# The last two output products of a state-space layer from high and low parts, and x loaded by pairs of chunks

### Which function is being tuned?

```python
def reference(x, ...):
    xn = layernorm(x)                       # x: 1 x 1024 x 512
    s = attn(xn)                            # a Mamba-2 layer, 128 heads of 64, 8 groups, state 128
    g = silu(ffn(xn))                       # silu(xn Wg') * (xn Wu') Wd', width 1376
    return x + s * g

def attn(x):                                # cut
    gate, hBC, dt = split(x @ in_proj_w.T)
    hs, B, C = split(silu(causal_conv4(hBC)))
    dt = clip(softplus(dt + dt_bias), 0, 100)
    Y = chunked_scan(hs * dt, A_log, B, C) + hs * D      # chunks of 128
    g = Y * silu(gate)                      # 1024 x 8192
    g = g * rsqrt(mean(g * g over each of 8 groups) + 1e-5)
    return (g * norm_w) @ out_proj_w.T      # 8192 -> 512
```

### What does the change do?

Four things are changed. The last two out products are made of three single-pass products each (high times high, low times high, high times low). The parts of their weights go into the rings `w_hi` and `w_lo`, free by then: ACT makes the high ones, POOL six of the eight low ones and DVE two. The parts of the gated values are made by ACT (high), POOL and DVE (low). And x is laid out in memory so that one load brings two chunks, with 4 KB in a row for each partition: four loads on the SP queue, where there were eight, four on SP's and four on ACT's.

```diff
@@ -179,7 +179,7 @@
     def dram(name, shape, kind="ExternalInput", dt=F32):
         return nc.dram_tensor(name, shape, dt, kind=kind).ap()
 
-    x = dram("x", [S, HID])
+    x = dram("x", [ST // 2, P, 2, HID])
     weights = dram("weights", [PAIRS, P, 2, 512])
     weights_out = dram("weights_out", [2, P, HT, HID])
     conv = dram("conv", [P, TILES * 5])
@@ -375,9 +379,9 @@
 
         @block.sync
         def _(sp):
-            def load_x(zs):
-                for z in zs:
-                    sp.dma_start(x_rows[z], x[z * P:(z + 1) * P, :]).then_inc(x_in[z], 16)
+            def load_x(qs):
+                for q in qs:
+                    sp.dma_start(x_pairs[q].rearrange("p (a e) -> p a e", a=2), x[q]).then_inc(x_in[q], 16)
 
             def load_weights(q):
 
@@ -390,10 +394,10 @@
                 r = q % RAW_PAIRS
                 sp.dma_start(raw[:, 2 * r:2 * r + 2, :], weights[q]).then_inc(w_in[r], 16)
 
-            load_x(range(0, ST // 2, 2))
+            load_x(range(ST // 4))
             load_weights(0)
-            load_x(range(ST // 2, ST, 2))
-            sp.wait_ge(x_in[ST - 2], 16)
+            load_x(range(ST // 4, ST // 2))
+            sp.wait_ge(x_in[ST // 2 - 1], 16)
             sp.dma_start(rows[:, :, :].rearrange("p a h -> p (a h)"),
                          head_rows.rearrange("a h -> (a h)").partition_broadcast(P)).then_inc(par_in, 16)
             sp.dma_start(cv[:, :], conv).then_inc(par_in, 16)
@@ -419,7 +423,7 @@
             sp.wait_ge(behind_set, QUADS * G)
             sp.dma_start(last_out[(G - 1) % 2], weights_out[1]).then_inc(last_out_in[1], 16)
             sp.wait_ge(mixed, G * QUADS)
-            sp.dma_start(x_own[:, :], x[OWN:S, :]).then_inc(own_in, 16)
+            sp.dma_start(x_own[:, :], x[ST // 2 - 1][:, 1, :]).then_inc(own_in, 16)
             for n2 in range(2):
                 cols = slice(n2 * HID // 2, (n2 + 1) * HID // 2)
                 sp.wait_ge(fin_dve, 6 + 2 * n2)
@@ -539,7 +543,21 @@
             mix_quad(G - 1, QUADS - 1)
             weighed_low(TILES - 2)
             gated_y(G - 1, 0)
+
+            def end_low(k):
+
+                pool.wait_ge(end_hi, k + 1)
+                pool.tensor_tensor(w_lo[:, k, :], last_out[(G - 2 + k // HT) % 2][:, k % HT, :],
+                                   w_hi[:, k, :].bitcast(F32), ALU.subtract).then_inc(end_lo, 1)
+
+            for k in range(HT):
+                end_low(k)
+            pool.wait_ge(g_hi_set, 2 * G - 1)
+            pool.tensor_tensor(g_lo[:, :, :], turned[:, :, :], g_hi[:, :, :].bitcast(F32),
+                               ALU.subtract).then_inc(g_lo_set, 1)
+            end_low(HT)
             group_rstd(G - 1)
+            end_low(HT + 1)
 
         @block.scalar
         def _(act):
@@ -552,9 +570,6 @@
 
             first_slot = [POS[w] for w in slot_weights(0)]
             second_slot = [POS[w] for w in slot_weights(1)]
-
-            for z in range(1, ST, 2):
-                act.dma_start(x_rows[z], x[z * P:(z + 1) * P, :]).then_inc(x_in[z], 16)
 
             act.wait_ge(filled, 2)
             act.activation(g_sum[:, :], power[:, 0:1], ACT.Identity).then_inc(table_set, 1)
@@ -777,9 +792,25 @@
             act.wait_ge(ht_mm, 2)
             act.activation(ff_h[:, HT_FIRST * P:FT * P], proj[0][:, 512:512 + (FT - HT_FIRST) * P], ACT.Copy,
                            scale=0.5).then_inc(ht_set, 1)
+
+            def end_high(h):
+
+                act.wait_ge(last_out_in[h], 16)
+                for i in range(HT):
+                    act.activation(w_hi[:, HT * h + i, :], last_out[(G - 2 + h) % 2][:, i, :],
+                                   ACT.Copy).then_inc(end_hi, 1)
+
+            end_high(0)
             weighed_high(TILES - 1)
+            end_high(1)
             square(G - 1, 0)
+            job_done(act, "out", G - 2, 1)
+            job_read(act, "turn", G - 1, 0)
+            act.activation(g_hi[:, :, :], turned[:, :, :], ACT.Copy).then_inc(g_hi_set, 1)
             square(G - 1, 1)
+            job_done(act, "past", G - 1, 1)
+            job_read(act, "turn", G - 1, 1)
+            act.activation(y_hi, y_diag[:, :].rearrange("p (i t) -> p i t", i=HT), ACT.Copy).then_inc(y_hi_set, 1)
             job_read(act, "gate", G - 1, 1)
             act.wait_ge(down_mm, 1)
             act.activation(gate_th[:, :], halves(proj[0], 0), ACT.Tanh, scale=0.5).then_inc(fin_act, 1)
@@ -791,7 +822,7 @@
 
             def statistics(zs):
                 for z in zs:
-                    dve.wait_ge(x_in[z], 16)
+                    dve.wait_ge(x_in[z // 2], 16)
                     dve.bn_stats(st6[:, z, :], x_rows[z]).then_inc(bn, 1)
 
             def variances(zs):
@@ -1094,6 +1125,13 @@
             read("turn", G - 1, 1)
             share(G - 2)
             sum_squares(G - 1, 1)
+            dve.wait_ge(y_hi_set, 1)
+            dve.tensor_tensor(y_lo, y_diag[:, :].rearrange("p (i t) -> p i t", i=HT), y_hi.bitcast(F32),
+                              ALU.subtract).then_inc(y_lo_set, 1)
+            for k in (HT + 2, HT + 3):
+                dve.wait_ge(end_hi, k + 1)
+                dve.tensor_tensor(w_lo[:, k, :], last_out[(G - 1) % 2][:, k - HT, :], w_hi[:, k, :].bitcast(F32),
+                                  ALU.subtract).then_inc(end_lo_dve, 1)
 
             dve.wait_ge(fin_act, 1)
             dve.scalar_tensor_tensor(out=ff_h[:, 0:HID], in0=gate_th[:, :], scalar=1.0, in1=halves(proj[0], 0),
@@ -1279,17 +1317,25 @@
                         own_product(dst[:, :], [(kind, hg, i) for i in range(HT)], lambda i: g_hi[:, i, :],
                                     lambda i: g_lo[:, i, :]).then_inc(done[b], 1)
                     else:
-                        job_read(pe, "turn", g, h)
-                        lhs = turned if h == 0 else y_diag[:, :].rearrange("p (i t) -> p i t", i=HT)
-                        pe.wait_ge(last_out_in[h], 16)
                         pe.wait_ge(flip_out, TILES)
+                        a_hi, a_lo = (y_hi, y_lo) if h else (g_hi, g_lo)
+                        made_hi, made_lo, count = (y_hi_set, y_lo_set, 1) if h else (g_hi_set, g_lo_set, 2 * G - 1)
                         for n2 in range(h + 1):
                             cols = slice(n2 * HID // (h + 1), (n2 + 1) * HID // (h + 1))
                             if h:
                                 dst = last_out_bank(n2)
-                            for i in range(HT):
-                                last = mm(dst[:, :], lhs[:, i, :], last_out[(G - 2 + h) % 2][:, i, cols], start=(i == 0),
-                                          stop=(i == HT - 1))
+                            for j, (a, t) in enumerate(((a_hi, w_hi), (a_lo, w_hi), (a_hi, w_lo))):
+                                if j == 0:
+                                    pe.wait_ge(made_hi, count)
+                                    pe.wait_ge(end_hi, HT * (h + 1))
+                                if j == 1:
+                                    pe.wait_ge(made_lo, count)
+                                if j == 2:
+                                    pe.wait_ge(end_lo, HT + 2 * h)
+                                    passed(pe, end_lo_dve, 2 * h)
+                                for i in range(HT):
+                                    last = mm(dst[:, :], a[:, i, :], t[:, HT * h + i, cols], start=(j == 0 and i == 0),
+                                              stop=(j == 2 and i == HT - 1))
                             last.then_inc(out_mm if h else done[b], 1)
 
             def hidden_turned(fs, dst):
@@ -1412,7 +1458,7 @@
         window = np.concatenate([np.zeros((first, HID), x.dtype), x[:S - first]])
         on = np.zeros((P, ST), np.float32)
         on[:, PRE - c:] = 1.0
-        cores.append({"x": window, "chunk_on": on, **shared})
+        cores.append({"x": np.ascontiguousarray(window.reshape(ST // 2, 2, P, HID).transpose(0, 2, 1, 3)), "chunk_on": on, **shared})
     return cores
 
 
```

More of the change, by code:

```diff
@@ L244, in whole @@
             return t[:, :, :].rearrange("p a b -> p (a b)")
-        x_rows = [t[:, k * 512:(k + 1) * 512] for t in (u[0], u[1], th, whole(x_dt)) for k in range(2)]
+        x_pairs = [u[0][:, :], u[1][:, :], th[:, :], whole(x_dt)]
+        x_rows = [t[:, k * 512:(k + 1) * 512] for t in x_pairs for k in range(2)]
         z_dt, dt, inv = (whole(t) for t in (mix[0], mix[1], skip))
@@ L256, in build_program @@
         x_own = seg[0]
+        y_hi, y_lo = (t[:, 0, :].rearrange("p (i t) -> p i t", i=HT) for t in (xw_hi, xw_lo))
         proj = [ctx.enter_context(nc.psum_tensor(n, [P, S], F32)) for n in ("proj0", "proj1")]
@@ L261, in build_program @@
         bank += [proj[1][:, 0:512], proj[1][:, 512:S]]
-        x_in = [sem(f"x_in{k}") for k in range(ST)]
+        x_in = [sem(f"x_in{k}") for k in range(ST // 2)]
         w_in = [sem(f"w_in{r}") for r in range(RAW_PAIRS)]
@@ L292, in build_program @@
                 "g_lo_set", "acc_set"))
```

(6 more changed lines are left out.)

### What did one profiled run look like?

The page is one execution under the profiler, slowest core; times in us unless marked ns, Lnnn a source line. Parts: engine busy times, 40 slices in busy tenths (PEclk is TensorE's granted clock), DMA queues, the critical chain, the costliest instruction groups (busy, mean ns, idle before and its releaser), DMA issues.

```text
span 737.5 us, 13067 instructions; the slowest of 8 cores (735.9 to 737.5 us)
## 1 busy us (share of the span) xinstructions
PE 727.3 (99%) x3752; PEld 609.8 (83%) x3752; DVE 629.5 (85%) x712; ACT 454.3 (62%) x704; POOL 564.9 (77%) x385
## 2 busy tenths in 40 slices
PE   7999999999999999999999999999999999999998
PEld 6778788888888888888888888888888888888874
DVE  4798999888897889888898888888898888888875
ACT  3865964658546775567646676477636676567640
POOL 2767797488984899578984899668993899658980
PEclk9999999999999999999999999999999999999999
DMA  6725344022231244122230233212340232512350
GB/s 159 211 83 204 93 137 144 29 87 87 86 143 40 79 141 167 35 86 87 87 143 30 86 127 140 79 58 85 102 157 29 87 112 89 200 41 78 112 180 21
DMA packets 20949, 76.31 MB, mean 103 GB/s; under 512 B 2704, under 2 KB 3344, under 8 KB 19600
## 3 DMA queue, kind: packets, MB, share of 16 engines
q1 hardware_dynamic: 19008, 65.98, 27.0%
q10 hardware_dynamic: 1872, 9.50, 3.6%
HBM read 75.15 MB, written 0.33 MB: 102 GB/s over the span
## 4 chain that ended last, share of the span: by engine, by line
PE 89%; DVE 3%; DMA 3%; issue 2%; ACT 1%; POOL 1%; SPq 1%; DVEq 0%; ACTq 0%; POOLq 0%
PE proj L1165 50%; PE bank L1154 12%; PE bank L1261 10%; PE flip L1320 7%; PE bank L1269 4%; PE flip L1322 2%; DMA x_dt<-x 1%; DMA raw<-weights 1%; PE bank L1165 1%; PE proj L1306 1%; PE bank L1274 1%; DVE u L1008 1%; PE proj L1261 1%; POOL w_lo L447 1%; PE proj L1291 0%
## 5 line engine op out<-in xcount | busy, mean ns | idle before, releaser
L447 POOL TENSOR_TENSOR w_lo<-raw,w_hi 128x512 fp32r<-128x512 f32 x219 | 324.0, 1507 | 47.1 <-ACT w_hi L551 47.1
L1008 DVE SCALAR_TENSOR_TENSOR u<-proj,cv,u 128x1021 f32<-128x1021 f32 (+2 forms) x216 | 276.2, 1279 | 18.3 <-ACT u L616 2.3
L486 POOL TENSOR_TENSOR xw_lo<-xw,xw_hi 128x896 fp32r<-128x896 f32 x63 | 134.6, 2136 | 81.4 <-ACT xw_hi L682 81.4
L689 ACT ACTIVATE th<-u 128x1024 f32<-128x1024 f32 x72 | 76.3, 1060 | 135.8 <-DVE u L1008 135.7
L1165 PE MATMUL proj<-xn_hi,w_lo 128*128 128x512 f32 x568 | 155.2, 395 | 1.2 <-DVE u L1008 1.2
L1165 PE MATMUL proj<-xn_hi,w_hi 128*128 128x512 f32 x568 | 152.3, 390 | 0.0
L1165 PE MATMUL proj<-xn_lo,w_hi 128*128 128x512 f32 x568 | 152.3, 390 | 0.0
L1017 DVE SCALAR_TENSOR_TENSOR u<-th,u 128x1024 f32<-128x1024 f32 x72 | 128.9, 1790 | 8.4 <-ACT th L689 8.4
L551 ACT ACTIVATE w_hi<-raw 128x512 fp32r<-128x512 f32 x225 | 125.8, 621 | 4.0 <-DVE cum_h L929 2.2
L1165 PEld LDWEIGHTS proj<-xn_lo,w_hi 128*128 128x128 f32 x568 | 106.6, 188 | 22.7
L1165 PEld LDWEIGHTS proj<-xn_hi,w_hi 128*128 128x128 f32 x568 | 106.6, 188 | 22.5
(11 more groups left out here) (191 smaller groups left out, 864.4 us busy)
## 6 DMA issues: line engine op xcount, KB each, us to landing
raw<-weights SPq DMA_DIRECT2D x115, 512.0 KB, 3.4
cum_rows<-cum_heads ACTq DMA_DIRECT2D x8, 1024.0 KB, 7.8
cum_rows<-weights_out SPq DMA_DIRECT2D x2, 1024.0 KB, 8.5
u<-weights SPq DMA_DIRECT2D x2, 512.0 KB, 5.0
u<-x SPq DMA_DIRECT2D x2, 256.0 KB, 5.8
u<-x ACTq DMA_DIRECT2D x2, 256.0 KB, 6.0
th<-weights SPq DMA_DIRECT2D x1, 512.0 KB, 3.3
th<-x ACTq DMA_DIRECT2D x1, 256.0 KB, 8.8
```

The costliest lines, as they stand in the source:

```text
L447: pool.tensor_tensor(w_lo[:, j % RING, :], raw[:, j % (2 * RAW_PAIRS), :], w_hi[:, j % RING, :].bitcast(F32), ALU.subtract).then_inc(lo_po ...
L486: pool.tensor_tensor(xw_lo[:, :, c:c + P], xw[:, t % 2, :].rearrange("p (z c) -> p z c", c=P), xw_hi[:, :, c:c + P].bitcast(F32), ALU.subt ...
L689: act.activation(th[:, :], u[n % 2][:, :], ACT.Tanh).then_inc(tanhed, 1)
L1008: dve.scalar_tensor_tensor(out=u[n % 2][:, back:S], in0=proj[n % 2][:, 0:S - back], scalar=cv[:, 5 * n + j:5 * n + j + 1], in1=u[n % 2][:, ...
```

### How long did it take before?

| What | Value |
|---|---|
| Time, median of 3 runs (lowest to highest) | 739.37 us (738.98 to 739.87) |
| The profiled execution's own time | 739.12 us |
| Its span on the slowest core, core 5 (all cores) | 737.5 us (735.9 to 737.5) |
| Granted TensorE clock, all cores | 1.000 |
| TensorE matmuls busy | 727.3 us, 99% |
| DVE busy | 629.5 us, 85% |
| POOL busy | 564.9 us, 77% |
| ACT busy | 454.3 us, 62% |
| One single-pass 128x512 matmul of high parts, mean (records overlap) | 0.390 us |
| ACT copy of 128x512 to a high part, mean | 0.621 us |
| POOL low part of 128x512, mean | 1.507 us |
| Load of 1 MB of last output weights at 712.24 us, issue to landing | 8.2 us |

### What happened to the run time?

The edit hardly moved the run time (+0.41%).

The changed kernel takes 742.37 us (median; its undisturbed runs lie between 742.08 and 742.53) where the kernel before takes 739.32 us: ratio 1.0041, 95% interval 1.0029 to 1.0052. It is slower by 3.05 us. The forecast was 740.4 us, with a range up to 741.7.

A forecast was written before the change was run, and what follows sets the result against it. The prediction took TensorE, busy 99% of the span, as the bound. From 739.4 us it added 1.6 (last turn 2.3 late less 0.7 saved in the first product) and took off 0.6 for x loads: 740.4 us, range 738.7 to 741.7.

The forecast's parts named there:

- the gain of 0.6 from the x loads: At the start: 4 KB runs and the first half of x ahead of all else give 0.6 us back (0 to 1.5).
- the last turn, 2.77 us late for 2.3: Near the end: ACT copies late-landing second weights before its square, DVE waits, and TensorE's last turn comes 2.3 us late.
- the products get cheaper by 0.7 and 0.5 us: Last two output products: single-pass matmuls save 0.7 us in the first and 0.5 us in the second.
- DVE's chain after the first product: From first output product to store: dependent DVE operations set the end, so it moves by 1.6 us, not 1.1.
- 0.65 had been counted: Before the last turn: square ends near 723.3 us, DVE's second operation for the last half starts near 723.95.
- POOL is idle, so most low parts are hidden: Near the end: POOL is idle from 718.0 us, so most low parts are hidden; no time was added for them.
- The way to a slower end that the forecast named: x no sooner, second weights later on the slowest core, ACT holding the end up by 2.2 us: 741.6 us; slower: 0.38.

### Why was the prediction wrong?

The change made the kernel 3.05 us slower (742.37 us for 739.32, ratio 1.0041, interval 1.0029 to 1.0052). The main cause: TensorE, which takes its work in order, waits 2.2 to 3.0 us for the last gated half where it waited 0.16. Two holds act side by side on that half: ACT, which copies the late-loaded second weights before the square that DVE waits for, and POOL, whose low parts slow DVE's two products from 0.68 to some 1.74 us each. With ACT's square put ahead of its copies the wait was 2.2 us on all cores, which is POOL's hold, and the kernel took 741.48 us (ratio 1.0024). With POOL's four low parts of the first weights left out, the cores whose load took 7.7 us or more still waited 2.19 to 3.52 us, which is ACT's hold, and the kernel took 742.34 us (1.0037). With both edits (four low parts that the result needs still left out) the wait was 0.16 us again and the kernel took 738.30 us, which is faster than the kernel before (0.9976). A second cost sits on top: on some cores the granted clock falls to 0.50 about the end of the wait, and that is another 1.38 us on the core that ended last.

The forecast was 740.4 us, at most 741.7. The profiled execution is 3.4 us longer than that of the kernel before, where 1.0 had been forecast. The 2.4 us between are three terms on its slowest core (core 0): the clock, which the forecast put at nothing, 1.38; the gain of 0.6 from the x loads, which did not come; and the last turn, 2.77 us late for 2.3. The clock is the largest, and it is what took the time out of the range: with the wait filled by transposes that keep the clock up the kernel took 740.78 us. The steps of the forecast:

- That the products get cheaper by 0.7 and 0.5 us was right. The twelve single-pass matmuls of the first end 2.8 us after the last down projection, and the 24 of the second come four in 0.48 us, the 0.12 us each that was estimated. Of this, 0.67 us reaches the end (11.84 us from the last turn to the last DVE operation, 12.51 before), because DVE's chain after the first product, and not TensorE, ends last; the forecast had said that as well.
- That ACT's copies wait for the load, so that the last turn comes 2.3 us late: the mechanism was right, shown by the trace and by the kernel with the square put ahead of the copies, where waits above 2.2 us vanished; the term was too small by half a microsecond. The turn came 2.77 us late: with a load of 8.5 us for 8.2 the square ended 0.15 us later than forecast, and from there to the start of DVE's second operation 0.97 us passed (0.17 to its first, 0.80 between the two) where 0.65 had been counted. In another execution of the change a load of 9.6 us made a wait of 4.06.
- That POOL is idle, so most low parts are hidden, was wrong, and here the forecast missed a mechanism. POOL was idle and its low parts are not on TensorE's path themselves. But they ran from 717.87 us beside the two products of `gate` with `e_cum` and of `y_off` with `gate`, whose operands all lie in SBUF, and those took 1.72 and 1.76 us; the addition of `proj`, a PSUM operand, at 718.62 us took 0.69 in the same POOL stretch. The Trainium skill, GPSIMD Engine Reference, section 1 "Specifications", says that POOL's SBUF interfaces are shared with VectorE, with "contention with DVE instructions in a 2-port perf mode or with two SBUF inputs"; these rows agree: the products with two SBUF inputs were slowed, the addition with one was not. That the low parts slow the products is shown by leaving them out, which brought 0.68 us back. The slower products gave the 2.2 us floor on the cores whose load was quick. As this hold ran in parallel with ACT's it added nothing on core 0, so it is not what put the forecast out; but it is why curing ACT alone gained only about 1.3 us by the ratios (1.0041 to 1.0024).
- The clock had no term at all. After waits of 2.19 to 3.00 us, cores 0, 5 and 7 fell to a granted clock of 0.50, the lower level of 1.2 GHz, for some 3 us, and needed 13.2 to 13.4 us from the last turn to the last DVE operation, where the others needed 11.84; core 2 waited 2.89 us and kept 1.00. With 18 idle transposes put into the wait all cores kept 1.00, and the time fell from 742.04 to 740.78 us on one chip. The Trainium skill, TensorE: Matmul & The Clock Gate, section "What's actually happening", has just two states, 1.2 and 2.4 GHz; the granted clock of 0.50 and 1.00 in this trace agrees.
- That the x loads give 0.6 us back was wrong: they give nothing that can be told. The last chunk of x did land some 0.4 us sooner (the load behind it is issued at 12.77 us for 13.19). But TensorE's first work hangs on the first half of x, whose second statistics started at 8.45 us for 8.23. The mean start of the last streamed output product over the cores is 698.02 us, 697.98 before, and the kernel before with the new x loads alone took 739.22 us, ratio 0.9996.

The way to a slower end that the forecast named, 741.6 us with later weights and no gain from the x loads, had both of these right; it lacked the clock, which carried the time past it. That it came out within 1 us of the measured time owes something to luck: the hold by POOL, over 2 us on every core, is in none of its terms and happened to lie in parallel with the one it had.

### What carries over to other kernels?

Work given to an idle engine is not hidden before two things are looked up in the trace: what stands behind it in that engine's own order (here a square behind a load of 8.5 us), and which operations of DVE with two SBUF operands run beside it on the path (here 2 x 1.05 us). Where two holds lie in parallel, each single cure shows little (here 1.3 and 0.3 us by the ratios, with intervals that overlap that of the change) and both together show it all (4.8 us); look at the cores one by one, as they differ in which hold ends last. And price an idle stretch of TensorE of 2 us or more at its length plus, on the slowest of eight cores, the slow clock behind it, 1.4 to 1.6 us here.

### What was unexpected of the hardware?

- After a wait of 2.19 us the granted clock fell on core 5 and on core 6 it did not, in one execution; in each of the four profiled executions with such waits left idle, two or three cores of the eight fell, and the slowest core was one of them every time. The fall can come while TensorE is at work again: on core 0 the clock was 0.78 in the last 0.76 us of the wait and 0.50 behind it, on core 5 it was still 1.00 to the end of the wait and 0.66 in the mean of the 1.81 us behind it.
- In the kernel with POOL's low parts left out, core 6, after a wait of 3.52 us, needed 14.51 us for the stretch that takes 11.84, at a mean clock of 0.77 from 720 to 735 us: the cost can be 2.7 us.
- The same 1 MB load took from 5.5 to 9.6 us, and which cores are slow changes from one execution to the next. It goes with when a core issues it: in all eight profiled executions of these kernels, every such load issued before 711.0 us of its core's span took 5.5 to 5.9 us, and every one issued after 711.6 us took 7.4 to 9.6. So the cores that come late to this point get the long loads on top. No run tests why.
